# Attention scores and maxima from four float32r part products, two heads side by side in the matmul array, all unit loops written out

### Which function is being tuned?

```python
x = x + 0.5 * _L0_ffn_ref(_layernorm(x), ...)      # top-2 experts
x = x + _L0_attn_ref(_layernorm(x), ...)           # linear attention
x = x + 0.5 * _L0_ffn_ref(_layernorm(x), ...)
x = x + 0.5 * _L1_ffn_ref(_layernorm(x), ...)      # top-1 experts
x = x + _L1_attn_ref(_layernorm(x), ...)           # softmax attention: the layer changed
x = x + 0.5 * _L1_ffn_ref(_layernorm(x), ...)

def _L1_attn_ref(x, Wq, bq, Wk, bk, Wv, bv, Wo, bo):     # 16 heads of width 8, 2048 tokens
    q = einsum('bsd,ed->bse', x, Wq) + bq                # k and v likewise; all float32
    scores = einsum('bhqd,bhkd->bhqk', q, k) / sqrt(8)
    attn = softmax(scores, axis=-1)
    out = einsum('bhqk,bhkd->bhqd', attn, v).reshape(b, s, 128)
    return einsum('bsd,ed->bse', out, Wo) + bo
```

### What was edited?

q and k are split in two float32r parts (a rounded high part and the rest) instead of three bfloat16 parts. A product has the four pairs of parts as 32 rows (33 for the maxima, 34 for the scores, with the rows of ones and shifts). Of two neighbouring heads one lies in partitions 0 to 63 and the other in 64 to 127; a slot of the maxima is now one pair of heads on the same 512 keys, and the reduction has two outputs. The loads of the parts, and of the shifts, are issued by GpSimd instead of SyncE. The values of all heads are kept in one table with a column of ones, 9 columns for a head instead of 32, and GpSimd copies none of them any more. The loops over units are unrolled on all engines.

```diff
-TERMS = 9
+TERMS = 4
 KROWS = TERMS * HD
+KMAX = KROWS + 1
 KFULL = KROWS + 2
+HALF = P // 2
+VC = HD + 1
...
-        q_dram = nc.dram_tensor("q_parts", [H, 3, HD, N], BF16, kind="Internal").ap()
-        k_dram = nc.dram_tensor("k_parts", [3, D, N], BF16, kind="Internal").ap()
+        q_dram = nc.dram_tensor("q_rows", [H, 2, HD, N], F32, kind="Internal").ap()
+        k_dram = nc.dram_tensor("k_rows", [H, 2, HD, N], F32, kind="Internal").ap()
...
+        def rows_of(j, rows):
+            return slice(HALF * (j % 2), HALF * (j % 2) + rows)
...
         def max_matmuls(pe, s, u, slot):
...
+            for r in range(2):
+                j = 2 * pair + r
+                at_q = q_cols(u, j) + tile * P
+                at_k = k_cols(u, j) + block * BANK
+                mm = nc.tensor.matmul(bank(3 + 2 * (slot % 2) + r), QS[rows_of(j, KMAX), at_q:at_q + P],
+                                      KS[rows_of(j, KMAX), at_k:at_k + BANK], start=True, stop=True)
+            mm.then_inc(s["max_raw"], 1)
...
+                nc.tensor.matmul(bank(i % 3), KS[rows_of(j, KFULL), at_k:at_k + P],
+                                 QS[rows_of(j, KFULL), at_q:at_q + BANK], start=True,
                                  stop=True).then_inc(s["score_ready"], 1)
...
-                    mm = nc.tensor.matmul(bank(7)[32 * j:32 * j + 32, :], vcur[:, parity, kt, j, :],
+                    mm = nc.tensor.matmul(bank(7)[32 * j:32 * j + VC, :], vcur[:, kt, n // NC * GH + j, :],
...
+                    scores(n, kt, 0)
+                    scores(n, kt, 1)
+                    if fill:
+                        maxima_at(fill[0])
+                    if turn:
+                        values_before()
+                    scores(n, kt, 2)
+                    if not turn:
+                        values_before()
+                    scores(n, kt, 3)
+                    if turn:
+                        turn_on_tensor(pe, s, n + 1, next_maxima)
+                    for at in fill[1:]:
+                        maxima_at(at)
...
-            with pe.Fori(0, UNITS // 4 - 1) as m:
-                for u in range(1, 5):
-                    unit(m * 4 + u, u % 2, True, True)
...
+            for n in range(UNITS):
+                unit(n, n < UNITS - 1, n < UNITS - 2)
...
-                nc.vector.tensor_reduce(halves[:, slot:slot + 1], bank(3 + 2 * (slot % 2), 2), AX.X,
+                nc.vector.tensor_reduce(halves[:, 2 * slot:2 * slot + 2],
+                                        bank(3 + 2 * (slot % 2), 2).rearrange("p (r n) -> p r n", r=2), AX.X,
                                         ALU.max).then_inc(s["max_read"], 1)
...
         def softmax_gpsimd(pool, s):
+            def load_keys(g, done):
+                for r in range(2):
+                    for half in range(2):
+                        first = HALF * r + half * 2 * HD
+                        rows = k_dram.rearrange("(a r) i d n -> r (i d) a n", r=2)[r]
+                        nc.gpsimd.dma_start(KS[first:first + 2 * HD, (g % 2) * 2 * N:(g % 2 + 1) * 2 * N]
+                                     .rearrange("p (a n) -> p a n", a=2),
+                                     rows[:, 2 * g:2 * (g + 1), :]).then_inc(done, 16)
+            def load_queries(u, done):
+                g, c = u // NC, u % NC
+                to = QS[:, q_cols(u, 0):q_cols(u, 0) + 2 * BANK]
+                for r in range(2):
+                    for i in range(TERMS):
+                        first = HALF * r + i * HD
+                        rows = q_dram.rearrange("(a r) i d n -> r i d a n", r=2)[r, i // 2]
+                        nc.gpsimd.dma_start(to[first:first + HD, :].rearrange("p (a n) -> p a n", a=2),
+                                     rows[:, 2 * g:2 * (g + 1), c * BANK:(c + 1) * BANK]).then_inc(done, 16)
+                nc.gpsimd.dma_start(to[KROWS:KROWS + HALF + 1:HALF, :], zero_rows[:, :]).then_inc(done, 16)
+            def put_shift(u):
+                pool.wait_ge(s["shift_split"], u + 1)
+                for part in range(2):
+                    row = KROWS + part
+                    nc.gpsimd.dma_start(QS[row:row + HALF + 1:HALF, q_cols(u, 0):q_cols(u, 0) + 2 * BANK],
+                                 shift_parts[:, part * P:(part + 1) * P]).then_inc(s["shift_in"], 16)
+            pool.wait_ge(s["row_consts"], 2)
+            pool.wait_ge(s["first_out"], 16 * 2)
+            load_queries(0, s["first_in"])
+            pool.wait_ge(s["k_out"], 16 * 2 * 2)
+            load_keys(0, s["first_in"])
+            pool.wait_ge(s["q_out"], 16 * 2)
+            for u in range(1, NC):
+                load_queries(u, s["chunks_in"])
+            load_keys(1, s["group_in1"])
+            for u in range(NC, 2 * NC):
+                load_queries(u, s["group_in1"])
             wait_normed(pool, s, T)
             for t in range(T):
                 x_tile = X[:, t * P:(t + 1) * P]
                 nc.gpsimd.tensor_tensor(x_tile, x_tile, BO1[:, :], ALU.add).then_inc(s["bo_added"], 1)
...
+            for u in range(UNITS):
+                put_shift(u)
+                if u >= NC and u % NC == 0 and u // NC < GROUPS - 1:
+                    g = u // NC + 1
+                    pool.wait_ge(s["score_ready"], u * STEPS)
+                    load_keys(g, s[f"group_in{g}"])
+                    for v in range(g * NC, (g + 1) * NC):
+                        load_queries(v, s[f"group_in{g}"])
```

More of the change, by code:

```diff
@@ L6 @@
 F32 = mybir.dt.float32
+F32R = mybir.dt.float32r
 BF16 = mybir.dt.bfloat16
@@ L41 @@
 GH = 4
-UNITS = (H // GH) * NC
-TERMS = 9
+GROUPS = H // GH
+UNITS = GROUPS * NC
+TERMS = 4
 KROWS = TERMS * HD
+KMAX = KROWS + 1
 KFULL = KROWS + 2
-PAD_FROM = KROWS // 32 * 32
+Q_LOADS = 2 * TERMS + 1
+K_LOADS = 4
+HALF = P // 2
+PAIRS = H // 2
+VC = HD + 1
 KEY_TILES = N // P
@@ L101, in macaron @@
         plan_big = sb("plan_big", [P, NT * E])
-        arena = sb("arena", [P, 16384])
         probs = sb("probs", [P, RING * BANK])
         osb = sb("osb", [P, UNITS * BANK])
-        VCUR = sb("VCUR", [P, 2 * KEY_TILES * GH * 32])
+        VCUR = sb("VCUR", [P, KEY_TILES * H * VC])
+        ones_row = sb("ones_row", [P, P])
+        zero_rows = sb("zero_rows", [GH * TC, P])
         blank_rows = osb[:, 0:NT * ROW].rearrange("p (j r) -> p j r", r=ROW)
-        VALL = XN
+        with nc.sbuf_tensor("arena", [P, 16384], F32) as arena:
+            pass
+        qk_rows = sb("qk_rows", [P, 16384], F32R)
         psum = ctx.enter_context(nc.psum_tensor("psum", [P, 8 * BANK], F32))
@@ L881, in top1_sync @@
                              y_dram[c * BANK:(c + 1) * BANK, :].rearrange("(t p) d -> p t d", p=P)).then_inc(y_in[c], 16)
[L884 to L891, removed]
+        QS = qk_rows[:, 0:4 * N]
+        KS = qk_rows[:, 4 * N:8 * N]
+        PARTS = [osb[:, i * 2 * N:(i + 1) * 2 * N].rearrange("p (a n) -> p a n", a=2) for i in range(2)]
+        vcur = VCUR[:, :].rearrange("p (t h c) -> p t h c", t=KEY_TILES, h=H)
+        halves = sb("halves", [P, 2 * SLOTS])
         minus_max = sb("minus_max", [P, GH * TC])
-        shift_parts = sb("shift_parts", [GH * TC, 2 * P], BF16)
+        shift_parts = sb("shift_parts", [GH * TC, 2 * P])
         warm_exp = sb("warm_exp", [P, E])
@@ L897, in macaron, with part_of, q_cols, k_cols @@
         recips = sb("recips", [P, 2 * GH * TC])
[L900 to L908, removed]
-        def bias_of(n):
[L911 to L927, removed]
+        Q_SIDE, K_SIDE = 0, 1
+        BLOCKS = [(Q_SIDE, 0)] + [(K_SIDE, c) for c in range(NC)] + [(Q_SIDE, c) for c in range(1, NC)]
+        def part_of(n, part):
+            side, c = BLOCKS[n]
+            return PARTS[side][:, part, c * BANK:(c + 1) * BANK]
+        def bias_of(n):
+            side = BLOCKS[n][0]
+            return QKV_BIAS[:, side:side + 1]
+        def q_cols(u, j):
+            return (2 * (u % (2 * NC)) + j // 2) * BANK
+        def k_cols(u, j):
+            return (2 * (u // NC % 2) + j // 2) * N
+        def rows_of(j, rows):
+            return slice(HALF * (j % 2), HALF * (j % 2) + rows)
         def turn_on_tensor(pe, s, u, more):
@@ L934, in turn_on_tensor @@
             nc.tensor.transpose(bank(3)[0:GH * TC, 0:P], minus_max[:, :], ident[:, :]).then_inc(s["max_turned"], 1)
[L938 to L944, removed]
-        def max_matmuls(pe, s, u, slot):
[L948 to L967, removed]
@@ new lines, in max_matmuls @@
+        def max_matmuls(pe, s, u, slot):
+            pair, tile, block = slot // (TC * NC), slot // NC % TC, slot % NC
+            if slot == 0 and u == 0:
+                pe.wait_ge(s["first_in"], 16 * (K_LOADS + Q_LOADS))
+                pe.wait_ge(s["ones_in"], 16 * 2)
+            if slot == 0 and u == 1:
+                pe.wait_ge(s["chunks_in"], 16 * Q_LOADS * (NC - 1))
+            if slot == 0 and u >= NC and u % NC == 0:
+                pe.wait_ge(s[f"group_in{u // NC}"], 16 * (K_LOADS + Q_LOADS * NC))
+            if slot >= 2 or u > 0:
```

(167 more changed lines are left out.)

109 lines of the change are left out of this document (16 added, 93 removed).

### What did one profiled run look like?

How to read it: one execution, slowest core, us unless ns; L and a number is a source line. 1 busy time by engine, 2 the same in 40 slices (tenths; PEclk the granted TensorE clock), 3 DMA queues, 4 the chain that set the end, 5 groups by cost and what they waited for, 6 DMA issues and landing times.

```text
span 1218.1 us, 21131 instructions
## 1 busy us (share of the span) xinstructions
PE 1051.6 (86%) x5729; PEld 421.7 (35%) x5730; DVE 841.5 (69%) x1293; ACT 715.4 (59%) x1442; POOL 166.9 (14%) x219
## 2 busy tenths in 40 slices
PE   8784935956899999998999999899999999997294
PEld 4373424932122222222222222222222222244194
DVE  5766642656978888887688888488888888424163
ACT  3542622742066777776677777477777777883172
POOL 2605634422000000000000000000000000000543
PEclk8896967976589999999899999799999999997597
DMA  9500002224100000010000000100000000000123
GB/s 241 74 1 1 0 31 55 61 64 131 38 34 34 8 1 1 1 38 27 16 1 1 1 7 35 41 1 1 1 1 1 1 1 1 1 1 18 51 66 93
DMA packets 41225, 35.97 MB, mean 30 GB/s; under 512 B 6080, under 2 KB 36416, under 8 KB 41152
## 3 DMA queue, kind: packets, MB, share of 16 engines
q1 hardware_dynamic: 38592, 29.65, 9.0%
q0 software_dynamic: 2560, 5.26, 1.3%
HBM read 22.14 MB, written 12.62 MB: 29 GB/s over the span
## 4 chain that ended last, share of the span: by engine, by line
PE 80%; DVE 10%; issue 3%; POOL 3%; DMA 2%; ACT 1%; SPq 0%; DVEq 0%; ACTq 0%; POOLq 0%
PE psum L1058 21%; PE psum L1045 21%; PE psum L961 18%; PE psum L339 5%; PE psum L680 4%; PE psum L691 4%; DVE halves L1142 3%; POOL sorted_in L851 2%; PE psum L264 2%; PE psum L291 2%; PE psum L277 1%; DVE stats L217 1%; DVE small L232 1%; DVE X L396 1%; DMA XT<-y_rows 1%
## 5 line engine op out<-in xcount | busy, mean ns | idle before, releaser
L1142 DVE TENSOR_REDUCE halves<-psum 128x1 f32<-128x1024 f32 x512 | 604.2, 1219 | 143.8 <-PE psum L961 143.5
L1239 ACT ACTIVATE probs<-psum 128x512 f32<-128x512 f32 x1024 | 535.4, 602 | 262.3 <-PE psum L1045 261.7
L961 PE MATMUL psum<-arena 72*128 (+1 forms) x1024 | 405.6, 405 | 20.3 <-DVE shift_parts L1157 6.7
L1045 PE MATMUL psum<-arena 74*128 (+1 forms) x1024 | 392.4, 389 | 10.1 <-issue 8.1
L1058 PE MATMUL psum<-probs,VCUR 128*32 128x512 f32 x2048 | 278.0, 615 | 0.2 <-ACT osb L1229 0.2
L1045 PEld LDWEIGHTS psum<-arena 74*128 (+1 forms) x1024 | 99.9, 98 | 346.3 <-issue 227.7
L961 PEld LDWEIGHTS psum<-arena 72*128 (+1 forms) x1024 | 99.2, 100 | 132.6 <-DVE halves L1142 41.8
L1293 POOL COPY VCUR<-XN x14 | 8.6, 613 | 718.9 <-PE psum L1058 718.9
L264 PE MATMUL psum<-ones 128*128 128x512 bf16 x69 | 28.5, 589 | 85.0 <-DMA sorted_in<-arena,dest 48.6
L1058 PEld LDWEIGHTS psum<-probs,VCUR 128*32 128x32 f32 x2048 | 40.6, 108 | 107.7 <-ACT probs L1239 95.7
L832 ACT ACTIVATE probs<-probs 128x512 f32<-128x512 f32 x48 | 30.2, 629 | 62.1 <-DVE probs L775 61.9
(11 more groups left out here) (160 smaller groups left out, 619.0 us busy)
## 6 DMA issues: line engine op xcount, KB each, us to landing
arena<-k_parts SPq DMA_DIRECT2D x48, 96.0 KB
arena<-q_parts SPq DMA_DIRECT2D x64, 72.0 KB
sorted_in<-osb SPq DMA_DIRECT2D x2, 1548.0 KB, 17.1
arena<-sorted_in SPq DMA_DIRECT2D x48, 64.5 KB, 1.9
W<-w SPq DMA_DIRECT2D x1, 2048.0 KB, 8.9
XT<-y_rows SPq DMA_DIRECT2D x8, 256.0 KB, 3.6
k_parts<-osb SPq DMA_DIRECT2D x4, 384.0 KB, 3.0
q_parts<-osb SPq DMA_DIRECT2D x12, 128.0 KB, 3.3
```

The costliest lines, as they stand in the source:

```text
L961: mm = nc.tensor.matmul(bank(3 + 2 * (slot % 2) + part), cols(QS, KROWS, head * BANK + tile * P, q_at(u), P), cols(KS, KROWS, head * 2 * N ...
L1045: nc.tensor.matmul(bank(i % 3), cols(KS, KFULL, j * 2 * N + kt * P, k_at(n), P), cols(QS, KFULL, j * BANK, q_at(n), BANK), start=True, sto ...
L1142: nc.vector.tensor_reduce(halves[:, slot:slot + 1], bank(3 + 2 * (slot % 2), 2), AX.X, ALU.max).then_inc(s["max_read"], 1)
L1239: nc.scalar.activation(probs[:, slot * BANK:(slot + 1) * BANK], bank(i % 3), ACT.Exp, scale=SCALE).then_inc(s["exp_done"], 1)
```

### How fast was the old version?

| | before |
|---|---|
| median of 3 runs | 1215.63 us (1214.89 to 1217.86) |
| span of the profiled execution | 1218.1 us |
| PE busy | 1051.6 us (86%) |
| DVE busy | 841.5 us (69%) |
| ACT busy | 715.4 us (59%) |
| POOL busy | 166.9 us (14%) |
| maxima reductions (L1142) | 512, mean 1219 ns |
| exponentials (L1239) | 1024, mean 602 ns |
| first exponential of the softmax layer | at 334.43 us |

### What happened to the run time?

Change in run time: +22.7%.

The changed kernel took 1494.99 us (median of 5 runs, 1481.85 to 1500.18) against 1216.45 us before (5 runs, 1214.89 to 1219.34): 1.227 times the time, 95% interval 1.221 to 1.233. The profiled execution of the changed kernel has a span of 1480.1 us.

A forecast was written before the change was run, and what follows sets the result against it. The prediction took TensorE to bound the layer, and summed 1216 - 75 (tiles) - 12 (last unit, loops) + 28 (start) + 10 (group changes) = 1167 us. It predicted 1168 us, range 1105 to 1245.

The forecast's parts named there:

- 1.5 + 1.07 = 2.6 us: Key tile on TensorE: eight weight loads at 0.192 us make 1.5 us, unchanged value products 1.07 us.
- A gain of 75 us: Attention tiles with maxima: about 240 gain 0.25 to 0.4 us each, 60 to 95 us, likeliest 75.
- the slow case: Attention: halves don't overlap, weight loads unhidden, tile 2.85 us or more, GpSimd delays; about 1255 us; chance of slower 0.22.
- The guess at TensorE's pace: Attention key tile: 2.6 us on TensorE, hardly above VectorE's own bound of about 2.45 us.
- 75 + 12 less 10: Attention: 75 us gained on tiles, about 12 on the last unit and removed loops, 10 lost at group changes.
- 28 us lost: Start of attention: first shift waits behind 80 loads that GpSimd issues in order; 28 us lost.
- 77 + 7 - 60: Start: 77 us of GpSimd issues, 7 us of bias additions, against about 60 us from first part to first exponential.
- The 10 us for later group changes: Two later group changes: 40 GpSimd issues, 38 us, nearly fill a unit of 42 us; 10 us lost.

### Why was the prediction wrong, and in which step?

**The clock.** The forecast took 2.85 us for a key tile of the kernel before (1.76 us for eight score and maxima products, 1.07 us for the value products), and worked out 1.5 + 1.07 = 2.6 us for the changed one. All these numbers come from a stretch with TensorE's clock granted in full, 2.4 GHz, and the forecast carried that clock over without a word. This is the step that failed. In the changed kernel the granted clock is 0.50 (1.2 GHz) through the attention, from its first exponential at 317.56 us to about 1324 us, and a tile takes 4.03 us. The value products took 1.07 us in a tile before, and take 1.83 us now. A gain of 75 us had been booked for about 240 tiles; at 4.03 - 2.85 us each they lose some 283 us. Neither the range (1105 to 1245 us) nor the slow case (1255 us, heads that don't overlap and loads that aren't hidden) held a clock that falls.

**The cause, shown.** The score and maxima products have 33 and 34 rows in place of 72 and 74. With these products run over the 64 rows of their half of the array, the added rows holding zeros, the clock stood at 0.95 to 1.00 in windows of 50 to 100 us from 380 us on, the tile took 2.58 us and the kernel 1175.13 us, where the changed kernel has a median of 1494.99 us. That is more rows, of no use to the result, and 320 us less. It is a single run, but the five of the changed kernel lie within 18 us. The narrower value products are not it: giving the changed kernel 32 columns back left it at 1506.26 us and 0.50, and the kernel before with 9 columns took 1204.73 us against 1213.63 us beside it. Nor is it a clock that never got started: 24 full-height bfloat16 products ahead of the first score lifted it to 1.00, and it was back at 0.50 within about 5 us of the attention's first product; the kernel took 1500.89 us. The few rows did this together with the float32r type: the same few rows read as bfloat16 gave 1278.42 us (below).

**What the busy share does not tell.** The attention began at 0.50 in the kernel before too, and there the clock rose at about 344 us, some 10 us after the first exponential at 334.43 us:

```profile
340.00:350.00 10.00, 9.55 (x46) 2.30 (x43) 6.99 (x7) 5.54 (x10) 0.00 (x0) 0.80 0.18 65
350.00:360.00 10.00, 9.55 (x55) 2.80 (x52) 8.61 (x8) 6.30 (x12) 0.00 (x0) 1.00 0.00 0
```

In the changed kernel TensorE was busy 99.65 of 100 us and stayed at 0.50 for about a thousand. The Trainium skill, page TensorE: Matmul & The Clock Gate, section "What's actually happening", says that the clock is set by how busy TensorE has been recently, and that activity lifts the throttle. The trace doesn't bear this out as long as activity means busy time; the measurement decides. With the same products over 64 rows, zeros among them, TensorE was busy only 96.31 of 100 us and the clock was 0.97.

**The type has a part too.** With the same few rows read as bfloat16 the kernel took 1278.42 us, 217 us less than the changed kernel, and its clock went to and fro between 0.50 and 1.00. With 64 bfloat16 rows it took 1125.67 us at a steady 1.00, and with 64 float32r rows 1175.13 us with a short fall at twelve of the fourteen changes of unit at which TensorE waits about 1 us for VectorE. With 64 bfloat16 rows it waits as long there (15.1 us in 14 waits), and the clock did not fall. So in either type 64 rows gave the better clock, and at either height bfloat16 did. Whether it is the type, or that the float32r products with their longer weight loads stand further apart, was not settled.

**The rest of the sum.** The guess at TensorE's pace was right once the clock is given: 2.6 us forecast, 2.58 us measured with 64 rows. At that pace the weight loads do matter: eight of them at 0.19 us are 1.5 us, and the eight products took 1.60 us. With bfloat16 reads (0.09 us a load) the tile went down to 2.39 us, which is VectorE's own pace. The two heads do overlap: a score product in one half and a maxima product in the other start in the same hundredth of a microsecond. The Trainium skill, page TensorE: Matmul & The Clock Gate, section "Why this matters for your kernels", says that products in different row groups run concurrently, starting at most 4 ns apart; the traces agree as far as they resolve it. From the first to the last exponential it was 711 us with 64 float32r rows against 766 us before, 55 us gained, where the forecast had 75 + 12 less 10, or 77 us.

**The start went the other way.** The forecast booked 28 us lost because the first shift (the first unit's row maxima, without which no score product starts) stands behind 80 DMA issues on GpSimd, at 957 ns each; its own terms, 77 + 7 - 60, give 24 us. The issues were shorter: 659 ns on average for the queries' rows, a median of 518 ns for the keys'. GpSimd was through with all of them and the bias additions at 311.58 us, and then stood idle 1.56 us until VectorE had the first shift. So its queue held nothing up, though only just. The first exponential came at 317.56 us, 16.9 us earlier than before, and most of that was won ahead of the maxima, whose first product started at 274.40 us against 288.71 us. The 10 us for later group changes didn't show either: the waits of TensorE in the attention name no DMA.

**Where the forecast came near.** With 64 rows the kernel took 1175.13 us, 7 us from the forecast of 1168 us. Part of that is luck: 22 us less were gained between the exponentials than forecast, while the first exponential, delayed by zeroing the added rows, came at 343.39 us, 9 us later than before where 28 us had been booked. From the kernel that was timed the forecast was 327 us away.

### What carries over to other kernels?

A product with fewer rows is not cheaper by itself (with bfloat16 reads at the high clock a tile took 2.39 us with 34 rows and with 64), and it can cost the clock of everything beside it: before packing short products into parts of the array, look at the granted clock of the stretch, and treat every matmul duration as valid only at the clock it was read at. If a stretch shows a busy share near 100% at a clock of 0.50, try the same products over more rows, filled with zeros, before touching anything else; here that was worth 320 us. A forecast for a change that takes rows out should hold a branch in which the clock halves, priced from rows of the same operations at 1.2 GHz.

### What did the runs show of the hardware that was not expected?

- TensorE at 99% busy stayed at 1.2 GHz for about 1000 us with float32r products of 33 and 34 rows in halves of the array beside its value products. With rows of zeros up to 64 the clock was 0.95 to 1.00.
- After a burst of 128-row products the clock stayed at 1.00 for less than 5 us of attention products, then fell to 0.50 and was still there at 1340 us.
- In the last unit, with no maxima products and with 128-row products between the 34-row ones, the clock of the changed kernel rose to 1.00 at about 1324 us.
- Number format and rows both have a part: bfloat16 with 33 and 34 rows had a mean clock of 0.709 over its span, float32r 0.60, bfloat16 with 64 rows 0.899, float32r with 64 rows 0.891.
- With 64 float32r rows, twelve of fourteen pauses of about 1 us at changes of unit were followed by some 3.4 us at half speed; with 64 bfloat16 rows none was.
- A float32r weight load of 128 columns took 0.19 us at the high clock, and 0.28 to 0.31 us at the low one; a bfloat16 load 0.09 to 0.10 us at the high one.
- GpSimd issued the plain two-dimensional DMAs of the changed kernel in 518 ns (keys, median), 554 ns (shifts, mean) and 659 ns (queries, mean), against 966 ns for the indirect ones in the same kernel.
